# A block of long convolutions and a spiking feed-forward layer: output projection one sequence ahead, second layer with still weights

### What does this kernel compute?

```python
q, k, v = u @ Wq.T + bq, u @ Wk.T + bk, u @ Wv.T + bv
k = causal_conv(k, k_kernel) + k_D * k
y = causal_conv(k * v, ssm_kernel) + k * v * D
y = (y * q) @ Wo.T + bo                      # output projection
x1 = layernorm(u + y)
h = square(relu(x1 @ W_fc.T))                # first layer, 256 -> 1024
s = h @ W_proj.T                             # second layer, 1024 -> 256
mem = 0
for _ in range(5):                           # counts of spikes, 0 to 5
    mem = 0.9 * mem + s - (mem > 1)
    spikes += mem > 1
out = layernorm(x1 + spikes / 5)
```

### Which lines change?

- `project_out(i + 1)` stands ahead of `up(i)`, and y is turned two sequences ahead, after `up(i)`; on VectorE `first_sum(i + 1)` stands ahead of the squares of i, and its `norm_shift` after the third of them.
- The second layer takes the weights wp16 as the operand that stays in the array and moves 512 tokens of h16 past it (before: h16 stayed, 256 channels of weights moved). Its output has channels on partitions, so 48 matmuls of 512 columns stand in place of 96 of 256.
- The counts come out with channels on partitions; `turn_counts(i - 1)`, eight matmuls with a bfloat16 identity between parts 3 and 4 of `up(i)`, turns them into the PSUM banks of the projection, where `second_sum` reads them.
- ScalarE's norm of x1 of i+1 comes ahead of the second norm of i-1. On GpSimd `root(0, i + 1)` comes ahead of the parts of h_lo, `root(1, i - 1)` behind them, then `add_bo` and `gather`.
- SyncE issues the load of u for sequence b+3 ahead of the store of sequence b, released by `sum1_ready`.

```diff
--- before.py
+++ after.py
@@ -178,6 +179,7 @@
         PC2 = ps[:, 6:8, :]
         PT = ps[:, 0:2, :]
         PW = ps[:, 2:4, :]
+        PN = PW.rearrange("p a (i n) -> p (a i) n", n=D)
         PH = ps[:, 4:6, :]
         PD = ps[:, 6:8, :]
 
@@ -370,14 +372,21 @@
                 sp.wait_ge(out_ready, b + 1)
                 sp.dma_start(out[bass.ds(b * NI, NI)].rearrange("i p n -> p i n"), out_buf[:, r]).then_inc(stored[r], 16)
 
+            def next_u(b, r):
+                sp.wait_ge(sum1_ready, b - 1)
+                load_u(b, r)
+
             load_u(0, 0)
             load_u(1, 1)
-            with sp.Fori(0, B // 2 - 1) as pair:
+            next_u(2, 0)
+            with sp.Fori(0, B // 2 - 2) as pair:
                 for r in range(2):
                     b = pair * 2 + r
-                    sp.wait_ge(moments1_ready, b + 1)
-                    load_u(b + 2, r)
+                    next_u(b + 3, 1 - r)
                     store(b, r)
+            next_u(B - 1, 1)
+            store(B - 4, 0)
+            store(B - 3, 1)
             store(B - 2, 0)
             store(B - 1, 1)
             for r in range(2):
@@ -485,10 +494,8 @@
 
             HI_LAG = 3
 
-            def body(i, r, first, last, turn=None):
-
-                if not first and not last:
-                    y_turn(i + 1)
+            def body(i, r, left, turn=None):
+                first = isinstance(i, int) and i == 0
                 if not first:
                     act.wait_ge(down_done, i * 2)
                 for f in range(FT + HI_LAG):
@@ -496,14 +503,18 @@
                         hidden_relu(i, f)
                     if f >= HI_LAG:
                         hidden_hi(i, f - HI_LAG)
+                if left > 1:
+                    y_turn(i + 2)
+                if left:
+                    if not first:
+                        act.wait_ge(sum2_ready, i)
+                    norm(0, i + 1, 1 - r)
+                    x_turn(i + 1, 1 - r)
                 if not first:
                     if turn is not None:
 
                         act.wait_ge(stored[1 - r], 16 * turn)
                     norm(1, i - 1, 1 - r)
-                if not last:
-                    norm(0, i + 1, 1 - r)
-                    x_turn(i + 1, 1 - r)
 
             act.wait_ge(y_ready, NG)
             nc.scalar.activation(y_seq[:, 0], y_by_token[:, :, :, 0], ACT.Copy).then_inc(y_seq_ready, 1)
@@ -514,13 +525,15 @@
             y_turn(1)
             norm(0, 0, 0)
             x_turn(0, 0)
-            body(0, 0, True, False)
-            body(1, 1, False, False)
-            body(2, 0, False, False)
-            with act.Fori(1, B // 2 - 1) as pair:
-                body(pair * 2 + 1, 1, False, False, pair)
-                body(pair * 2 + 2, 0, False, False, pair)
-            body(B - 1, 1, False, True, B // 2 - 1)
+            body(0, 0, 2)
+            body(1, 1, 2)
+            body(2, 0, 2)
+            with act.Fori(1, B // 2 - 2) as pair:
+                body(pair * 2 + 1, 1, 2, pair)
+                body(pair * 2 + 2, 0, 2, pair)
+            body(B - 3, 1, 2, B // 2 - 2)
+            body(B - 2, 0, 1, B // 2 - 2)
+            body(B - 1, 1, 0, B // 2 - 1)
             act.wait_ge(stored[1], 16 * (B // 2 - 1))
             norm(1, B - 1, 1)
 
@@ -537,6 +550,8 @@
 
             nc.gpsimd.affine_select(out=causal, in_=causal, compare_op=ALU.is_ge, fill=0.0,
                                     base=0, pattern=[[1, P]], channel_multiplier=-1).then_inc(id_done, 1)
+            pool.wait_ge(id_done, 1)
+            nc.gpsimd.tensor_copy(ident16[:, :], ident[:, :]).then_inc(id_done, 1)
             pool.wait_ge(part_max_done, 1)
             nc.gpsimd.partition_all_reduce(all_max[:, 0:NST], part_max[:, 0:NST], P, bass.bass_isa.ReduceOp.max
                                            ).then_inc(all_max_done, 1)
@@ -580,7 +595,7 @@
 
             def gather(i, r):
 
-                if not isinstance(i, int):
+                if not isinstance(i, int) or i >= 2:
                     pool.wait_ge(y_turned, i - 1)
                 nc.gpsimd.tensor_copy(y_seq[:, r], y_by_token[:, :, :, bass.ds(i, 1)].rearrange("p i d b -> p i (d b)")
                                       ).then_inc(y_seq_ready, 1)
@@ -610,23 +625,25 @@
             gather(1, 1)
             root(0, 0)
             add_bo(1, 1, 1)
+            gather(2, 0)
 
             def body(i, r, nth, left, first=False):
 
+                if left:
+                    root(0, i + 1)
                 for f in range(FT):
                     h_part(i, f)
-                    if f == 4 and not first:
-                        root(1, i - 1)
-                if left:
-                    root(0, i + 1)
+                if not first:
+                    root(1, i - 1)
                 if left > 1:
-                    gather(i + 2, r)
                     add_bo(i + 2, r, nth)
-
-            body(0, 0, 2, 2, True)
+                if left > 2:
+                    gather(i + 3, 1 - r)
+
+            body(0, 0, 2, 3, True)
             with pool.Fori(0, B // 2 - 2) as pair:
-                body(pair * 2 + 1, 1, pair + 2, 2)
-                body(pair * 2 + 2, 0, pair + 3, 2)
+                body(pair * 2 + 1, 1, pair + 2, 3)
+                body(pair * 2 + 2, 0, pair + 3, 3)
             body(B - 3, 1, B // 2, 2)
             body(B - 2, 0, 0, 1)
             body(B - 1, 1, 0, 0)
@@ -732,30 +749,32 @@
             def turn_y(i, r):
                 pe.wait_ge(y_seq_ready, i + 1)
                 if not isinstance(i, int) or i >= 2:
-                    pe.wait_ge(x_lo, i)
-                    pe.wait_ge(x_hi, i)
+                    pe.wait_ge(x_lo, i - 1)
+                    pe.wait_ge(x_hi, i - 1)
                 turn(y_seq[:, r], y_turned)
 
             def project_out(i):
                 pe.wait_ge(yT_ready, i + 1)
                 if not isinstance(i, int) or i >= 1:
-                    pe.wait_ge(moments1_ready, i)
+                    pe.wait_ge(sum1_ready, i)
+                if not isinstance(i, int) or i >= 3:
+                    pe.wait_ge(sum2_ready, i - 2)
                 for j in range(NI):
                     for t in range(DT):
                         last = nc.tensor.matmul(PW[:, j // 2, (j % 2) * D:(j % 2 + 1) * D], yT[:, t, j * P:(j + 1) * P],
                                                 wo[:, t], start=(t == 0), stop=(t == DT - 1))
                 last.then_inc(wo_done, 1)
 
-            def turn_x(i, r):
+            def turn_x(i, r, y_before=True):
                 pe.wait_ge(x1_ready, i + 1)
-                if isinstance(i, int) and i == 0:
-                    pe.wait_ge(yT_ready, 2)
+                if y_before:
+                    pe.wait_ge(yT_ready, i + 2)
                 turn(x1[:, r], x_turned)
 
-            def up(i, r):
+            def up(i, r, parts):
                 pe.wait_ge(x_hi, i + 1)
                 pe.wait_ge(x_lo, i + 1)
-                for f in range(FT):
+                for f in parts:
                     if not (isinstance(i, int) and i == 0 and f < 2):
                         pe.wait_ge(relu_ready, i * FT + f - 1)
                     k = 0
@@ -766,10 +785,9 @@
                             k += 1
                     last.then_inc(up_done, 1)
 
-            def down_part(i, j, f, h, w, first, last):
-
-                return nc.tensor.matmul(PD[:, j // 2, (j % 2) * D:(j % 2 + 1) * D],
-                                        h16[:, h, f, j * P:(j + 1) * P], wp16[:, w, f], start=first, stop=last)
+            def down_part(t, f, h, w, first, last):
+
+                return nc.tensor.matmul(PD[:, t], wp16[:, w, f, t * P:(t + 1) * P], h16[:, h, f], start=first, stop=last)
 
             def down_first(i):
 
@@ -777,33 +795,46 @@
                     pe.wait_ge(stair, i * STAIRS)
                 for f in range(FT):
                     pe.wait_ge(h_hi, i * FT + f + 1)
-                    for j in (0, 2):
-                        for w in range(2):
-                            down_part(i, j, f, 0, w, f == 0 and w == 0, False)
+                    for w in range(2):
+                        down_part(0, f, 0, w, f == 0 and w == 0, False)
                 for f in range(FT):
                     pe.wait_ge(h_lo, i * FT + f + 1)
-                    for j in (0, 2):
-                        down_part(i, j, f, 1, 0, False, f == FT - 1)
-
-            def down(i, j):
-                for f in range(FT):
+                    last = down_part(0, f, 1, 0, False, f == FT - 1)
+                last.then_inc(down_done, 1)
+
+            def down_second(part):
+                for f in range(FT // 2 * part, FT // 2 * (part + 1)):
                     for h, w in ((0, 0), (0, 1), (1, 0)):
-                        last = down_part(i, j, f, h, w, f == 0 and (h, w) == (0, 0), f == FT - 1 and h == 1)
-                last.then_inc(down_done, 1)
-
-            def body(i, r, last):
```

(75 more changed lines are left out.)

### What does the profiler show before the change?

How to read it: one execution, slowest core, us unless ns; L and a number is a source line. 1 busy time by engine, 2 the same in 40 slices (tenths; PEclk the granted TensorE clock), 3 DMA queues, 4 the chain that set the end, 5 groups by cost and what they waited for, 6 DMA issues and landing times.

```text
span 1028.6 us, 27885 instructions
## 1 busy us (share of the span) xinstructions
PE 791.5 (77%) x12032; PEld 648.2 (63%) x12032; DVE 712.0 (69%) x1087; ACT 521.7 (51%) x560; POOL 385.7 (37%) x306
## 2 busy tenths in 40 slices
PE   0186878787768888845499888898888998889983
PEld 0186878787767787845356566665566665666652
DVE  6983555555536665747559877888777878778884
ACT  3475646574645565431445544555445555455551
POOL 0261211121101112200455446655456544565542
PEclk9998989898888989976589998999899989989997
DMA  9898898888767788897000111100111101111001
GB/s 347 287 300 225 181 237 181 227 182 222 177 135 164 157 184 179 184 209 206 20 1 1 42 41 41 41 18 22 41 41 41 36 5 41 41 41 39 2 21 41
DMA packets 39292, 118.35 MB, mean 115 GB/s; under 512 B 3872, under 2 KB 23200, under 8 KB 31008
## 3 DMA queue, kind: packets, MB, share of 16 engines
q1 hardware_dynamic: 37824, 114.71, 43.3%
q10 hardware_dynamic: 1376, 2.23, 0.6%
HBM read 106.69 MB, written 27.01 MB: 130 GB/s over the span
## 4 chain that ended last, share of the span: by engine, by line
issue 25%; DMA 20%; POOL 19%; PE 18%; DVE 14%; ACT 3%; POOLq 0%; SPq 0%; DVEq 0%; ACTq 0%
DMA arena<-kpad_dram 18%; POOL arena L596 10%; PE ps L670 10%; PE ps L648 4%; POOL arena L603 2%; DVE arena L1048 2%; DVE arena L956 2%; POOL arena L585 2%; PE ps L764 2%; DVE arena L1067 2%; POOL arena L590 2%; DVE arena L939 2%; POOL arena L600 1%; PE ps L771 1%; PE ps L728 1%
## 5 line engine op out<-in xcount | busy, mean ns | idle before, releaser
L670 PE MATMUL ps<-arena 128*128 128x64 f16 (+3 forms) x6144 | 190.7, 187 | 78.6 <-DVE arena L956 41.8
L596 POOL TENSOR_TENSOR arena<-arena 128x512 f16<-128x512 f32 x128 | 165.8, 1314 | 198.0 <-ACT arena L484 194.3
L670 PEld LDWEIGHTS ps<-arena 128*128 128x128 f16 x6144 | 185.8, 101 | 81.9 <-issue 80.6
L432 ACT ACTIVATE arena<-arena 64x3584 f16<-64x3584 f16 x60 | 188.7, 3182 | 51.4 <-DVE arena L939 51.3
L648 PE MATMUL ps<-arena 128*128 128x96 f16 x3072 | 150.6, 214 | 74.4 <-DVE arena L901 51.2
L771 PE MATMUL ps<-arena 128*128 128x256 f16 x1536 | 192.7, 287 | 8.7 <-POOL arena L596 6.1
L648 PEld LDWEIGHTS ps<-arena 128*128 128x128 f16 x3072 | 144.9, 103 | 77.1 <-issue 71.1
L771 PEld LDWEIGHTS ps<-arena 128*128 128x128 f16 x1536 | 157.3, 104 | 42.1 <-POOL arena L596 10.8
L764 PE MATMUL ps<-arena 128*128 128x512 f16 x768 | 170.5, 382 | 2.5 <-DVE arena L1074 2.5
L939 DVE TENSOR_TENSOR arena<-arena 64x512 f16<-64x512 f16 x128 | 67.1, 533 | 151.3 <-DMA arena<-kpad_dram 151.2
L555 POOL TENSOR_TENSOR arena<-arena 128x512 f16<-128x512 f32 x32 | 42.7, 1337 | 278.5 <-ACT arena L426 278.5
(11 more groups left out here) (91 smaller groups left out, 702.2 us busy)
## 6 DMA issues: line engine op xcount, KB each, us to landing
arena<-kpad_dram SPq DMA_DIRECT2D x128, 512.0 KB, 6.9
kpad_dram<-ksplit_dram SPq DMA_DIRECT2D x16, 1024.0 KB, 12.1
qy<-in_uT SPq DMA_DIRECT2D x8, 1024.0 KB, 17.5
arena<-in_u SPq DMA_DIRECT2D x16, 512.0 KB, 4.1
out<-arena SPq DMA_DIRECT2D x16, 512.0 KB, 3.0
arena<-in_k SPq DMA_DIRECT2D x2, 512.0 KB, 4.8
ksplit_dram<-arena ACTq DMA_DIRECT2D x2, 512.0 KB, 3.8
arena<-in_wfT SPq DMA_DIRECT2D x1, 1024.0 KB, 13.8
```

The lines of the kernel that those rows point to most:

```text
L432: nc.scalar.activation(*shifted(windows_of(0, s, half)), ACT.Copy).then_inc(c1_copied, 1)
L596: nc.gpsimd.tensor_tensor(h16[:, 1, f], h_square[:, f % 4], h16[:, 0, f], ALU.subtract).then_inc(h_lo, 1)
L670: last = nc.tensor.matmul(out[:, ch * COL + delta * B:(ch + 1) * COL], win[:, delta * P:(delta + 1) * P], data(xp, ch)[:, 0:cols], start=( ...
```

### How fast was the old version?

| | |
|---|---|
| time, median of 3 runs | 1033.93 us (1029.09 to 1037.75) |
| the profiled execution: its time, its span | 1030.6 us, 1028.6 us |
| busy share of the span: TensorE, VectorE, ScalarE, GpSimd | 77%, 69%, 51%, 37% |
| granted TensorE clock, mean | 0.894 of full speed |
| second stage, one sequence (start of `up` to start of `up`) | 31.3 to 32.7 us |

### Faster or slower?

Faster: a run takes 5.8% less time than it did.

The changed kernel takes 973.53 us (median of 4 runs, 971.58 to 975.92) against 1034.65 us of the kernel before, measured with it. The ratio is 0.9416 with a 95% interval of 0.9368 to 0.9464.

What follows compares the result with a forecast made beforehand. TensorE was taken to set the second stage's pace. Terms brought a sequence from 31.55 to 27.5 us, 28.3 with VectorE's allowance; 3.2 us saved over 14 sequences is 45 us, so 1034 - 45 = 989 us, range 979 to 1006.

Steps and rivals of the forecast that it cites:

- The 3.12 us before x is turned: TensorE's wait before turning x in the second stage; claimed to vanish because x1 is ready some 4 us before it is needed.
- About 1.8 us of slow clock: TensorE's transposes and matmuls right behind the wait before x is turned; claimed about 1.8 us a sequence saved.
- The granted clock of 0.81: TensorE's clock behind the wait before x is turned, put at 0.81 against 1.00 in the dense 22.5 us.
- The second layer with half the weight loads: TensorE's second layer streams the same columns with half the weight loads; claimed 0.3 us off a sequence.
- GpSimd's parts of h_lo stay at 1.30 us: GpSimd's eight parts of h_lo in each sequence; claimed to stay as fast as before, 1.30 us each.
- The turned counts cost 0.7 us: Eight short matmuls added on TensorE to turn the counts; claimed to add about 0.7 us a sequence.
- The wait for h_lo grows by 0.5 us: TensorE reaches the h_lo products sooner and waits about 0.8 us against 0.33; claimed 0.5 us given back.
- The sum of these: One second-stage sequence: 31.55 - 3.12 - 1.8 - 0.3 + 0.7 + 0.5 = 27.5 us, before any allowance.
- The allowance of 0.8 us for slips of VectorE: VectorE thought nearly full, its small norm instructions behind GpSimd's gather; 0.8 us added, making a sequence 28.3 us.
- one sequence of 31.55 us: Starting time of a second-stage sequence in the kernel before, from which the saving of 3.2 us each over 14 was taken.
- First and last sequence should stay nearly as they were: First and last sequence of the second stage; claimed nearly unchanged, so the gain counts over 14 sequences only.
- The way to the other side: Rival: VectorE and TensorE form a loop costing 1.5 us more per sequence, 1055 us; slower by over 1% given 0.03.

### Why the kernel is faster, and why the forecast was too careful

The main cause of the outcome is that TensorE no longer stands idle before it turns x. In the kernel before it waited 3.12 us there in every sequence, because the chain from the projection through the sum, GpSimd's root and the norm ended too late, and the wait also pulled its clock down for what followed, 1.95 us more. In the changed kernel that place shows no idle time, the granted clock is 1.00 instead of 0.93 over twelve sequences, and a sequence takes 27.64 us instead of 31.85 us. Three experiments show this. Matmuls of no use put into the wait, with the chain to x1 left as it was, took 1.82 us off a sequence and made the whole 1.8% faster: that is the clock. The second layer with its weights held still, put into the kernel before without the new order, left the wait at 3.14 us and the time where it was (ratio 1.0024). The new order and the new loads of u, with the second layer as before, removed the wait and made the kernel 3.5% faster.

The order does not earn the 5.8% by itself. With the old second layer a sequence takes 29.29 us, since VectorE gets the first half of the output only after three quarters of the matmuls and adds up counts in the memory that GpSimd works in. Releasing the first half late in the changed kernel, and nothing else, cost 0.64 us a sequence. The remaining 1.0 us goes with GpSimd's eight parts of h_lo, 12.25 instead of 11.28 us, beside a second sum of 2.17 instead of 1.21 us; this share was read from traces and not tested by itself. And with the old list of loads the changed kernel took 1019 us (ratio 0.983), because GpSimd waited 11.0 us a sequence for u. In both of these kernels the wait before x was gone and the granted clock was 1.00 in the steady sequences, and still a sequence took 29.29 and 31.10 us. The order removes the wait; the second layer's form and the earlier loads keep other waits from taking its place.

Point by point:

- The 3.12 us before x is turned go, with x1 ready some 4 us ahead: right, in full, though x1 was ready only 2.6 us ahead.
- About 1.8 us of slow clock go with them: right; it was 1.95 us. The granted clock of 0.81 named for the time behind the wait came from a window that took in the wait itself. Behind the wait of that sequence it was 0.72.
- The second layer with half the weight loads gives 0.3 us: too much; a quarter takes 2.59 us instead of 2.62 us, 0.1 us in all. Half the weight loads, with the same columns to stream, left its time nearly as it was.
- GpSimd's parts of h_lo stay at 1.30 us: right, 1.31 us.
- The turned counts cost 0.7 us: 0.45 us.
- The wait for h_lo grows by 0.5 us: the waits and joints in the second layer grew by 0.6 us, most of it in a new wait for h_hi of 0.47 us, which was not foreseen.
- The sum of these was 27.5 us a sequence; measured were 27.64 us. The terms were of the right kind, but that they met so closely is in part luck: a start 0.3 us too low and 0.2 us too much for the second layer stood against 0.15 us too little for the clock and 0.25 us too much for the counts.
- The allowance of 0.8 us for slips of VectorE, which made 28.3 us of it, is the step that failed, and the largest single error: 28.3 less 27.64 is 0.66 us, 9 us over 14 sequences. It rested on VectorE being nearly full, and it was not. Its busy time in a sequence fell from 25.6 to 23.7 us (307.16 and 283.87 us over twelve). Most of that is in the two small norm instructions of a sequence, which stood beside a part of h_lo and the copy that gathers y, and took 1.37 us each on average before and 0.65 us after (in the rows below, two before and two after). In the changed kernel VectorE waits 0.74 us a sequence for TensorE ahead of its first comparisons, and 1.41 us of work added to it lengthened a sequence by only 0.35 us. What lateness there was is in the 0.6 us of waits above.

```profile
752.64 1.11 DVE L1059 SCALAR_TENSOR_TENSOR arena<-arena 128x4 f32<-128x4 f32 x1 [0.91 <-POOL arena L603]
758.14 1.85 DVE L1059 SCALAR_TENSOR_TENSOR arena<-arena 128x4 f32<-128x4 f32 x1 [1.40 <-POOL arena L603]
...
750.33 0.16 DVE L1093 SCALAR_TENSOR_TENSOR arena<-arena 128x4 f32<-128x4 f32 x1
766.77 1.18 DVE L1093 SCALAR_TENSOR_TENSOR arena<-arena 128x4 f32<-128x4 f32 x1
```

- The gain was taken from one sequence of 31.55 us; the mean of twelve was 31.85 us, since every third came with 7.23 us instead of 5.86 or 6.09 us behind the wait. That is another 4 us over 14 sequences. The last of the 14 gained only 0.6 us, though: in the kernel before the wait was 1.43 us there and the clock stayed up behind it, so 3.6 us have to be taken off again.

```profile
983.18 1.09 PE L728 MATMUL ps<-ident,arena 128*128 128x128 f32 x8 [1.43 <-ACT arena L468]
```

- "First and last sequence should stay nearly as they were": they gave 6 us. From the first turning of y to the body of the second sequence it took 53.65 us before and 50.72 us after, as the projection of the second sequence now fills TensorE's wait of 2.46 us ahead of the first layer, which takes 10.52 us instead of 12.62 us. From the start of the last sequence's first layer to the end it took 41.87 and 38.53 us; TensorE's waits in that last second layer fell from 3.99 to 1.42 us. With 9, 4 and 6 us more than forecast, less 3.6 us, the gain comes to about 60 us.
- The way to the other side, a loop through VectorE that makes a sequence longer, exists, but the changed kernel stays just inside it: it appears when the first half is released late or the counts stay in SBUF, and even then at 28.3 to 29.3 us, well under 31.85 us.

### What carries over to other kernels?

A wait of TensorE can cost its length and a slow clock behind it, here 3.12 and 1.95 us: count both, from the mean of many rounds and not from one, and where the wait can't go, fill it. Before adding a safety term to a sum of rows, ask which engine would have to be late and by how much; here 1.41 us of added work on that engine cost 0.35 us. When a chain is moved one round ahead, move its loads with it: leaving them cost 43 of the 60 us here. And look for VectorE instructions with both operands in SBUF beside a busy GpSimd.

### What was not expected of the hardware?

- A wait of 3.14 to 3.16 us before the turning of x did not always slow the clock: with the still weights alone, 4 of 13 such waits were followed by the full clock (the 12 matmuls behind them took 2.75 us, against 3.36 to 4.90 us behind the other nine). In the changed kernel waits of 0.47 us never did.
- Which operand stays in the array made almost no difference to TensorE: 24 matmuls of 256 columns took 2.62 us from start to start of the next group, 12 matmuls of 512 columns 2.59 us, while the weight loads counted as busy fell from 648.2 to 565.5 us over the kernel.
- One sum with both operands in SBUF took 1.22 us while GpSimd was idle and 2.17 us beside GpSimd's work. With one operand in PSUM it took 1.21 us beside GpSimd's work, and GpSimd's own eight instructions took 11.28 us instead of 12.25 us.
